# Target attention on one core: keys asked for one chunk further ahead, weight placing and the next query at the head of a round, output rows kept on chip and stored twice

### What is the reference?

```python
q = target_key @ W_target.T
k = jnp.einsum('bld,ed->ble', item_keys, W_item)
v = jnp.einsum('bld,ed->ble', item_values, W_value)
scores = jnp.einsum('bd,bld->bl', q, k) / scaler          # scaler = 8
scores = scores + -100000000.0 * (1.0 - mask.astype(scores.dtype))
w = jax.nn.softmax(scores, axis=1)
return jnp.einsum('bl,bld->bd', w, v)
```

### What does the change do?

From round three on, the second chunk of the next round's keys stands at the head of a round's loads and the first chunk of the round after it stands in the middle. GpSimd multiplies both key chunks of the next round before it spreads any weights of this one. TensorE makes the query of the round after next at the head of a round, behind the VectorE multiply of the next round's second chunk and ahead of all value products, not ahead of the fourth. ScalarE copies that query and takes the next exponentials earlier in its round. VectorE takes the reciprocal behind the softmax of the next round. Output rows of all rounds stay in a wider buffer and are stored as rounds 0 to 13 and rounds 14 to 15.

```diff
-    out_v = out.rearrange("(q r) d -> r q d", r=ROUNDS)
+    out_v = out.rearrange("(q r) d -> q r d", r=ROUNDS)
...
-        out_sb = sb("out_sb", [P, D])
+        out_sb = sb("out_sb", [P, ROUNDS, D])
...
             load_keys(1, 1, False)
-            with sp.Fori(1, ROUNDS - 3) as r:
+            for r in (1, 2):
                 load_keys(r + 1, 0, False)
                 load_values(r, 0, False)
                 load_values(r, 1, False)
                 load_keys(r + 1, 1, False)
+                if r == 2:
+
+                    load_keys(r + 2, 0, False)
                 load_values(r, 2, False)
                 load_values(r, 3, False)
-
+            with sp.Fori(3, ROUNDS - 2) as r:
+                load_keys(r + 1, 1, False)
+                load_values(r, 0, False)
+                load_values(r, 1, False)
+                load_keys(r + 2, 0, False)
+                load_values(r, 2, False)
+                load_values(r, 3, False)
             last = ROUNDS - 1
-            load_keys(last - 1, 0, False)
-            load_values(last - 2, 0, False)
-            load_values(last - 2, 1, False)
-            load_keys(last - 1, 1, False)
-            load_keys(last, 0, False)
-            load_values(last - 2, 2, False)
-            load_values(last - 2, 3, False)
             load_keys(last, 1, False)
...
             def body(r, first):
-                pool.wait_ge(keys_in[0], 16 * (r + 1))
-                multiply(r + 1, 0)
-                for t in range(RT - 1):
+                for c in range(CHUNKS):
+                    pool.wait_ge(keys_in[c], 16 * (r + 1 + c))
+                    multiply(r + 1, c)
+                for t in range(RT):
                     spread_weights(r, t, first)
-                pool.wait_ge(keys_in[1], 16 * (r + 2))
-                multiply(r + 1, 1)
-                spread_weights(r, RT - 1, first)
...
                 chunk(r, 0)
-
-                invert(r - 1)
                 dve.wait_ge(keys_in[1], 16 * (r + 1))
                 chunk(r, 1)
                 softmax(r)
 
+                invert(r - 1)
+
...
-            def store_out(r, first):
+            def scale_out(r):
                 act.wait_ge(out_ready, r + 1)
                 act.wait_ge(recip_ready, r + 1)
-
-                if not first:
-                    act.wait_ge(out_stored, 16 * r)
-                nc.scalar.mul(out_sb[:, :], out_ps[:, 0:D], recip[:, 0:1]).then_inc(out_copied, 1)
-                act.wait_ge(out_copied, r + 2)
-                act.dma_start(out_v[r], out_sb[:, :]).then_inc(out_stored, 16)
+                rows = out_sb[:, r, :] if isinstance(r, int) else (
+                    out_sb[:, bass.ds(r, 1), :].rearrange("p r d -> p (r d)"))
+                nc.scalar.mul(rows, out_ps[:, 0:D], recip[:, 0:1]).then_inc(out_copied, 1)
+
+            def store_out(r0, r1):
+
+                act.wait_ge(out_copied, r1 + 1)
+                act.dma_start(out_v[:, r0:r1, :], out_sb[:, r0:r1, :]).then_inc(out_stored, 16)
...
-            def body(r, first, left, early):
-                evacuate(r, 0, first)
+            def body(r, first, left):
                 if left == 2:
                     stage_target(r + 2, target_t[:, bass.ds((r + 2) * P, P)], False)
+                    copy_query(r + 2, False)
+                evacuate(r, 0, first)
                 evacuate(r, 1, first)
+                if left:
+                    exps(r + 1, False)
+                if left == 2:
+                    cast_mask(r + 2, raw_mask(r + 2), False)
                 evacuate(r, 2, first)
-                if left == 2:
-                    copy_query(r + 2, False)
-                if early:
-                    exps(r + 1, False)
                 evacuate(r, 3, first)
                 copy_mixed(r)
-                if left and not early:
-                    exps(r + 1, False)
-                store_out(r, first)
+                scale_out(r)
                 if left:
                     copy_weights(r + 1, False)
-                if left == 2:
-                    cast_mask(r + 2, raw_mask(r + 2), False)
...
+            store_out(0, ROUNDS - 2)
+            body(ROUNDS - 2, False, 1)
+            body(ROUNDS - 1, False, 0)
+            store_out(ROUNDS - 2, ROUNDS)
+            act.wait_ge(out_stored, 32)
...
             with pe.Fori(0, ROUNDS) as r:
                 place_weights(r)
+
+                pe.wait_ge(multiplied, CHUNKS * (r + 2))
+                make_query(r + 2)
                 cross_products(r, 0)
                 cross_products(r, 1)
                 pick(r, 0)
                 cross_products(r, 2)
                 pick(r, 1)
-
-                pe.wait_ge(multiplied, CHUNKS * (r + 2))
-                make_query(r + 2)
                 cross_products(r, 3)
```

More of the change, by code:

```diff
@@ L228, in _ @@
             body(0, True)
-            with pool.Fori(1, ROUNDS - 2) as r:
+            with pool.Fori(1, ROUNDS - 1) as r:
                 body(r, False)
[L232 to L237, removed]
         @block.vector
@@ L296, in _ @@
                 softmax(r)
+                invert(r - 1)
             nc.vector.memset(credit[:, 0:1], 0.0).then_inc(multiplied, CHUNKS)
-            invert(ROUNDS - 1)
             for t in range(RT):
@@ L305, in _ @@
                     own[:, :].unsqueeze(1).to_broadcast([P, LI, TB]), ALU.mult).then_inc(spread_ready[t], 1)
+            invert(ROUNDS - 1)
         @block.scalar
@@ L420, in _ @@
             cast_mask(1, raw_mask(1), False)
[L421 to L425, removed]
+            body(0, True, 2)
+            with act.Fori(1, ROUNDS - 2) as r:
+                body(r, False, 2)
             act.sem_inc(target_staged, 2)
-            body(ROUNDS - 2, False, 1, True)
-            body(ROUNDS - 1, False, 0, False)
-            act.wait_ge(out_stored, 16 * ROUNDS)
+            store_out(0, ROUNDS - 2)
[3 more added lines that the diff above has]
+            act.wait_ge(out_stored, 32)
         @block.tensor
```

### What did one profiled run look like?

One profiled execution on the slowest core, in us unless ns is written; L12 is line 12 of the kernel. 1 busy time (PEld: TensorE's weight loads), 2 busy tenths in 40 slices (PEclk: granted clock), 3 DMA queues, 4 the chain that ended last, 5 costly groups with the idle time before them and its releaser, 6 DMA issues.

```text
span 509.5 us, 15472 instructions
## 1 busy us (share of the span) xinstructions
PE 235.7 (46%) x6749; PEld 209.5 (41%) x6749; DVE 394.4 (77%) x128; ACT 79.5 (16%) x296; POOL 308.5 (61%) x99
## 2 busy tenths in 40 slices
PE   2115455546453453554336453463554436506357
PEld 1105345445342443443235442453444335405356
DVE  1988698977887777887777887777987777887944
ACT  1031020202102030110202102030110202003021
POOL 1609649493956838486483956838587483953910
PEclk9965758567777777757776675767657676557788
DMA  9999999999999999999999999999999999999992
GB/s 355 416 432 432 418 425 423 433 421 428 431 443 420 424 426 429 431 438 430 420 426 430 430 432 437 424 421 430 429 432 434 433 418 427 422 405 417 426 424 115
DMA packets 17429, 212.52 MB, mean 417 GB/s; under 512 B 4080, under 2 KB 4240, under 8 KB 5264
## 3 DMA queue, kind: packets, MB, share of 16 engines
q1 hardware_dynamic: 14912, 211.77, 97.8%
q10 hardware_dynamic: 2512, 0.69, 0.6%
HBM read 211.93 MB, written 0.52 MB: 417 GB/s over the span
## 4 chain that ended last, share of the span: by engine, by line
DMA 50%; DVE 35%; POOL 5%; issue 4%; PE 3%; ACT 1%; SPq 1%; DVEq 0%; POOLq 0%
DMA key<-in_r_item_keys 50%; DVE dots L272 20%; DVE key L267 14%; POOL key L200 3%; PE cross L491 2%; POOL spread L210 2%; PE placed_ps L476 1%; SPq L151 0%; ACT exps_sb L343 0%; DVE spread L303 0%; PE mixed_ps L500 0%; DVE scores L278 0%; PE out_ps L506 0%; PE query L445 0%; SPq L133 0%
## 5 line engine op out<-in xcount | busy, mean ns | idle before, releaser
L200 POOL TENSOR_TENSOR key<-key,query_sb 128x1920 f32<-128x1920 f32 x32 | 136.5, 4266 | 169.2 <-DMA key<-in_r_item_keys 150.7
L491 PE MATMUL cross<-value,spread 128*32 128x64 f32 x6400 | 150.4, 273 | 181.2 <-issue 93.3
L267 DVE TENSOR_TENSOR key<-key,query 128x4480 f32<-128x4480 f32 x32 | 154.2, 4819 | 94.5 <-DMA key<-in_r_item_keys 82.4
L491 PEld LDWEIGHTS cross<-value,spread 128*32 128x32 f32 x6400 | 141.5, 146 | 193.2 <-issue 181.8
L272 DVE TENSOR_REDUCE dots<-key 128x100 f32<-128x6400 f32 x32 | 218.2, 6820 | 3.3 <-POOL key L200 2.3
L210 POOL TENSOR_TENSOR spread<-weights,own 128x1600 f32<-128x1600 f32 x60 | 171.8, 2884 | 7.9 <-ACT weights L354 7.9
L476 PE MATMUL placed_ps<-exps_sb,place 128*128 128x200 f32 x128 | 45.8, 535 | 55.0 <-ACT exps_sb L343 54.8
L361 ACT COPY crossed<-cross 128x64 f32<-128x64 f32 x64 | 13.6, 213 | 304.8 <-PE cross L491 304.7
L476 PEld LDWEIGHTS placed_ps<-exps_sb,place 128*128 128x128 f32 x128 | 37.5, 310 | 57.3 <-ACT exps_sb L343 56.9
L343 ACT ACTIVATE exps_sb<-scores,shift 32x200 f32<-32x200 f32 x64 | 29.4, 459 | 33.1 <-DVE shift L281 31.9
L500 PE MATMUL mixed_ps<-fold,crossed 128*64 128x32 f32 x128 | 21.3, 252 | 3.4 <-ACT crossed L361 2.4
(11 more groups left out here) (31 smaller groups left out, 36.3 us busy)
## 6 DMA issues: line engine op xcount, KB each, us to landing
value<-in_r_item_values SPq DMA_DIRECT2D x63, 1600.0 KB, 21.9
key<-in_r_item_keys SPq DMA_DIRECT2D x31, 3200.0 KB, 18.7
key<-in_r_item_keys SPq DMA_DIRECT2D x4, 800.0 KB, 7.0
mask_raw<-in_r_mask SPq DMA_DIRECT2D x1, 1600.0 KB, 19.6
value<-in_r_item_values SPq DMA_DIRECT2D x1, 768.0 KB, 11.6
out<-out_sb ACTq DMA_DIRECT2D x16, 32.0 KB, 10.7
value<-in_r_item_values SPq DMA_DIRECT2D x1, 512.0 KB, 12.2
target_sb<-in_r_target_key SPq DMA_DIRECT2D x1, 384.0 KB, 19.5
```

Source lines behind the costliest of these rows:

```text
L200: nc.gpsimd.tensor_tensor(key_sb[c][:, 0:PI, :], key_sb[c][:, 0:PI, :], query_sb[:, :].unsqueeze(1).to_broadcast([P, PI, D]), ALU.mult).th ...
L267: nc.vector.tensor_tensor(key_sb[c][:, PI:, :], key_sb[c][:, PI:, :], query[:, 0:D].unsqueeze(1).to_broadcast([P, CI - PI, D]), ALU.mult). ...
L491: last = nc.tensor.matmul(cross[t % 2][q:q + TB, 0:D], spread[:, t, i, :], value_sb[t][:, i * D:(i + 1) * D], start=(i < COLS), stop=(i >= ...
```

### How fast was the old version?

| | before |
|---|---|
| median of 3 runs | 510.49 us (509.18 to 510.86) |
| time of the profiled execution | 511.66 us |
| its span in the trace | 509.5 us |
| DMA moved | 212.52 MB, mean 417 GB/s |
| VectorE busy | 394.4 us (77%) |
| GpSimd busy | 308.5 us (61%) |
| TensorE matmul busy | 235.7 us (46%) |
| ScalarE busy | 79.5 us (16%) |

### What was expected?

The prediction took the load queue, busy for 97.8% of the span, to set the time; +4.0 opening, -1.1 stores, -1.7 and -0.3 at the end summed to +0.9, so 511.3 us, range 509.3 to 513.0.

### Faster or slower?

Run time went up by 0.71%.

The changed kernel takes 515.12 us (median of 9 runs, 514.36 to 515.57) against 511.09 us for the kernel before (median of 9, 509.18 to 513.64): 1.0071 times as long, 95% interval 1.005 to 1.0093. The profiled execution has a span of 513.0 us against 509.5.

The account below looks back on a forecast made before the run.

Parts of the forecast that it names:

- The opening: Round 0: spreads and value products stand behind round 1's second key chunk, so the load queue runs dry about 4 us: +4.0.
- A second loss: Steady rounds: the moved loads carry the same bytes and buffers come free several us early, so the new order buys nothing.
- The stores: Output stores: small packets hold the engines about 3 us; the same bytes at the key queue's rate cost 1.1: -1.1 us.
- The end: Last rounds: last VectorE key multiply starts sooner and a product's copy stops waiting, -1.7 us; a query leaves the chain, -0.3.
- The copy that waited 1.7 us behind the exponentials: At the end: exponentials leave ScalarE before the product ending at 488.33 must be copied, instead of waiting until 490.03: -1.7 us.
- The query that leaves the last round's chain: Last round: a query made inside it leaves the chain, -0.3 us.
- The rival that the prediction gave: Opening: the queue holds enough to bridge it, only about 1 us is lost, leaving 508.4 us; chance for faster 0.15.

### Why the prediction failed

It forecast 511.3 us, within 0.3% of before; the kernel took 515.12 us against 511.09, slower by 4.0 us, outside the range of 509.3 to 513.0. (Its terms add up to +0.9 us, which on its 510.49 us is 511.4.)

**The main cause** is the one the prediction named first, and it had it too small. With two key chunks multiplied before any weights are spread, the first product of round 0 ends only at 65.2 us, when the queue has had nothing left to fetch for over 3 us, and the one queue that carries 211.77 MB stands empty until 66.5 us. Nothing later makes it good, since the queue is full for the rest. Changing round 0 alone in the kernel before raised the time from 510.34 to 516.37 us; setting round 0 alone back in the changed kernel brought it to 510.82 us, 1.0005 times the kernel before.

**The opening was put at 4.0 us and cost 5.8 by the bytes not moved, 4.6 by the landings of all later loads.** The prediction took the moment when GpSimd could start on the next keys in the kernel before (63.95 us) as the moment when the queue runs dry, and added 2 us to the end of the first product (65.9) before data would move again. Both ends of the gap were off. In the changed kernel the last load of the queue landed at 62.5 us, and the mean engine was idle sooner: the DMA share is 0.54 in the window from 60 to 62 us and 0.04 in the next, so it had drained by about 61.1 us. By the Trainium skill, page "DMA: Bandwidth & Descriptors", section "Anatomy of one DMA — SWDGE (gpsimd) path", the semaphore follows only when the last byte is confirmed in the target memory; its path is GpSimd's, and no row here shows the receipt by itself. The other end was earlier than put: the request at 65.28 us moves data from about 66.5. Over 8 us the queue moved 104 GB/s where it had moved 413, 2.5 MB, 5.8 us. The first values of round 1 landed 5.5 us later than before, and the loads from the second key chunk of round 2 on 4.6 us later, as the kernel before lost 0.9 us there by itself.

**A second loss was put at nothing.** The prediction held that the new load order changes nothing since each buffer comes free several us before its turn. That held for the steady rounds: 429 GB/s from 140 to 430 us in both kernels. It did not hold where the order is switched. In round 2 two key chunks stand one behind the other. The second is asked for at 111.9 us, when the first, ahead of it in the queue, is 3.5 us from being in use (115.4 us), and it landed 9.0 us behind the first, where 7.6 is the pace of a full queue. From 100 to 140 us the rate is 407 GB/s for 428, with a DMA share of 0.98: a loss of 2.0 us by the bytes and 1.5 by the landings, without a visible hole. The kernel before has the same pair of chunks at its end, where the rate is 416 GB/s from 430 to 480 us and that of the changed kernel 428; but its loads there landed at the full pace, so this is no time that the changed kernel gets back. With the load order alone set back the low rate moved from the early place (424 GB/s) to the late one (419), and the time was 514.96 us, so the load order made at most a small part of the 4.0 us. What lowers the rate and delays the landing is open. The thin margin does not do it alone: in the kernel before two key chunks were asked for 3.2 us before the load ahead landed (at 444.3 and 459.5 us), and both landed 7.6 us behind it.

**The stores were put at -1.1 us.** Alone they gave 509.02 against 510.34 us, not clear of the noise; in the traces they were worth 0.6 to 0.9 us. That small packets hold the engines longer than large ones agrees with the fall of their queue's share from 0.6% to 0.4%; the size was put a little large.

**The end was put at -2.0 us and gave 2.4, but for other reasons in part.** The copy that waited 1.7 us behind the exponentials now waits 0.03 us, as foreseen. But the product ahead of it ended 18.15 us after the last key multiply began, not 17.57, which took 0.6 back; and the placing of the last weights took 1.59 us where it had taken 2.99, because TensorE had its clock of 2.4 GHz there and not 1.2 (granted clock over the placing 1.00, before 0.52). With nothing but its stores changed, the kernel before had the fast placing too, in the old order, and needed 36.8 us from that key multiply to the end; the changed kernel needed 36.3. With round 0 alone changed in the kernel before, the placing was slow (2.81 us) and it took 38.9, like the 38.7 of before. So at a like clock the order itself is worth 0.5 us (36.8 to 36.3) to 1.4 us (38.9, less 1.2 of placing, to 36.3); the rest goes with the clock of the execution. The query that leaves the last round's chain was put at -0.3 and is worth 0.1: from the last spreading to the end of the fourth product it is 10.63 us for 10.75. That product took 1.92 us for 1.65, as its last values landed only at 508.5 us, so the late loads now bound the end as well.

The sum by the landings: +4.6 for the opening, +1.5 behind it, -0.6 in the steady rounds (the stores), +0.4 in the last rounds gives the 5.9 us by which the last keys are later; less 2.4 at the end, 3.5 us of span. The prediction had +4.0, nothing, -1.1 and -2.0. The rival that the prediction gave, a queue full enough to bridge the opening, is ruled out by the two windows at 8 and 0 GB/s.

### What carries over to other kernels?

Where one queue is busy all the time, check a new order of work in the first round by itself: in the steady rounds a key chunk is asked for some 11 us before its turn (it lands 18.6 us after the request, and 7.6 of these are its own transfer), while the opening had no such margin, and the empty stretch was never made up. Date the moment a queue runs dry by its bytes and busy share in windows of 2 us or less, not by when a consumer could start in the other kernel. Check a loss that such windows show against the times at which the loads land, as only these delay the consumers. A gain at the end should be compared among executions with the same granted clock before it is put down to the new order.

### What did the hardware show beside that?

The VectorE step that scales the sums and adds the mask, with both inputs on chip, takes 0.37 us by itself. With GpSimd spreading weights at the same time, as the new order has it in nearly every round, its mean is 1318 ns for 408 (median 1350 for 367). The page's lines, before and after:

```profile
L278 DVE SCALAR_TENSOR_TENSOR scores<-dots,mask_f 128x200 f32<-128x200 f32 x16 | 6.5, 408 | 0.5
```

```profile
L272 DVE SCALAR_TENSOR_TENSOR scores<-dots,mask_f 128x200 f32<-128x200 f32 x16 | 21.1, 1318 | 0.5
```

In the kernel with round 0 set back one of them began at 92.16 us, near the start of a spread, and ended at 95.20, when that spread had ended at 94.97. It looks like waiting for the whole other instruction. The Trainium skill, page "SBUF — State Buffer", section "Who interferes with whom", says that a VectorE instruction with two inputs in SBUF contends with a GpSimd instruction that reads SBUF, and calls the lock on the ports that they share an exclusive one; by the reading above the trace agrees. It hardly cost anything here, as VectorE still waits 80.8 us for keys over the whole span.

The other surprise is that the busy share hides a part of the loss: 0.98 against 1.00 goes with 407 against 428 GB/s, so the GB/s column is the one to read.
